# Ten or eleven of 26 edge columns on TensorE in place of seven or eight, and one feature-major scan in place of sixteen

**Trace summary.** How to read it: one execution, slowest core, us unless ns; L and a number is a source line. 1 busy time by engine, 2 the same in 40 slices (tenths; PEclk the granted TensorE clock), 3 DMA queues, 4 the chain that set the end, 5 groups by cost and what they waited for, 6 DMA issues and landing times.

```text
span 17324.4 us, 141150 instructions
## 1 busy us (share of the span) xinstructions
PE 9109.6 (53%) x35402; PEld 7254.5 (42%) x35402; DVE 6803.1 (39%) x15074; ACT 4875.2 (28%) x5919; POOL 9399.4 (54%) x9892
## 2 busy tenths in 40 slices
PE   3555555555255555555544555555555366666664
PEld 2444444444144444444433444444444255555553
DVE  3444444444344444444443444444444222222222
ACT  1222222222122222222222222222222233333331
POOL 4555555555645555555554555555555566666565
PEclk7666677777577777777776666677777677777776
DMA  2222222222122222222222222222222111111111
GB/s 70 66 67 65 66 66 66 65 66 67 35 74 66 67 65 66 66 66 65 66 57 62 67 65 66 66 65 65 66 67 64 26 33 31 31 33 31 32 32 22
DMA packets 656277, 988.74 MB, mean 57 GB/s; under 512 B 220256, under 2 KB 413057, under 8 KB 655992
## 3 DMA queue, kind: packets, MB, share of 16 engines
q0 software_dynamic: 316416, 549.56, 14.9%
q1 hardware_dynamic: 339832, 438.86, 8.4%
HBM read 858.23 MB, written 129.43 MB: 57 GB/s over the span
## 4 chain that ended last, share of the span: by engine, by line
PE 30%; issue 25%; DVE 24%; another core or an unknown queue 18%; POOL 1%; DMA 1%; DVEq 1%; ACT 0%; ACTq 0%; SPq 0%; POOLq 0%
PE pY L643 24%; DVE msg L800 9%; DVE gathered L225 8%; DVE run L828 4%; PE pY L645 4%; DVE xe L743 2%; PE pY L663 1%; POOL gathered L467 1%; DMA edge_w<-in_edge_w 0%; DVEq L193 0%; DMA conv_table<-rows 0%; PE pT L663 0%; DVEq L845 0%; PE pY L409 0%
## 5 line engine op out<-in xcount | busy, mean ns | idle before, releaser
L643 PE MATMUL pY<-part,hot_key 128*128 128x400 f32 x28768 | 8031.3, 429 | 6815.6 <-issue 4076.2
L467 POOL DMA_INDIRECT gathered<-conv_table,idx x7068 | 6716.5, 950 | 6145.2 <-DVE idx L845 3948.1
L643 PEld LDWEIGHTS pY<-part,hot_key 128*128 128x128 f32 x28768 | 6586.7, 238 | 7225.0 <-issue 4326.5
L743 DVE TENSOR_REDUCE xe<-pY 128x16 f32<-128x400 f32 x3596 | 1970.4, 571 | 9589.0 <-remote 5299.6
L467 POOL DMA_INDIRECT gathered<-max_table,idx x2232 | 2116.3, 948 | 1413.3 <-DVE idx L845 722.1
L514 ACT ACTIVATE apart<-keys,zone_lane 128x1024 f16<-128x1024 f16 x1984 | 2164.3, 1138 | 610.6 <-PE pY L645 304.6
L519 ACT ACTIVATE hot_key<-apart 128x1024 fp32r<-128x1024 f16 x1984 | 1989.2, 1043 | 123.2 <-issue 92.3
L719 ACT COPY pT<-attr 128x152 f32<-128x152 f32 x372 | 107.5, 289 | 6552.2 <-DVEq L778 6515.5
L645 PE MATMUL pY<-near_mask,not_near 128*128 128x400 bf16 x3596 | 1476.1, 410 | 444.8 <-issue 444.3
L800 DVE TENSOR_REDUCE msg<-gathered 128x304 f32<-128x2736 f32 x744 | 1564.6, 2103 | 25.5
L828 DVE TENSOR_TENSOR_SCAN run<-same,run,msg 128x26 f32<-128x26 f32 x7936 | 1482.8, 261 | 1.4 <-DVE msg L800 0.8
(11 more groups left out here) (119 smaller groups left out, 1588.7 us busy)
## 6 DMA issues: line engine op xcount, KB each, us to landing
keys<-key_rows SPq DMA_DIRECT2D x496, 256.0 KB
nears<-near_rows SPq DMA_DIRECT2D x496, 256.0 KB
gathered<-conv_table,idx POOLq DMA_INDIRECT x7068
scanned<-run SPq DMA_DIRECT2D x496, 208.0 KB
attr<-in_attr SPq DMA_DIRECT2D x372, 104.0 KB
gathered<-max_table,idx POOLq DMA_INDIRECT x2232
conv_table<-rows SPq DMA_DIRECT2D x42, 504.0 KB, 3.2
gathered<-scanned,idx POOLq DMA_INDIRECT x392
```

Of the source, the lines that this page charges most:

```text
L467: e.indirect_dma_start(out=G[s][:, t, 0:width], out_offset=None, in_=table[:, :], in_offset=bass.IndirectOffsetOnAxis(ap=idx[s][:, t:t + 1 ...
L643: e.matmul(pG[bank], hot_key[s][:, z, at:at + P], part[:, z * NEAR:(z + 1) * NEAR, :], start=(z == 0 and k == 0), stop=False)
L743: e.tensor_reduce(xe[s][:, j * D:(j + 1) * D], pG[j % BANKS].rearrange("p (r d) -> p d r", d=D), AX.X, ALU.max).then_inc(s_pick.sem, 1)
```

**Old kernel.**

- time, median of 3: 17317.65 us (17316.96 to 17322.73)
- profiled execution: 17326.29 us, span 17324.4 us
- granted TensorE clock, mean: 0.717
- TensorE busy: 9109.6 us (53%)
- VectorE busy: 6803.1 us (39%)
- ScalarE busy: 4875.2 us (28%)
- GpSimd busy: 9399.4 us (54%)
- chain that ended last: PE 30%, issue 25%, DVE 24%, another core or an unknown queue 18%

**Reference program.**

```python
def _nnconv(x, src, dst, edge_attr, ew, eb, rw, rb):
    W = (edge_attr @ ew + eb).reshape(edge_attr.shape[0], x.shape[1], rw.shape[1])
    xj = x[src]
    msg = jnp.einsum('ei,eio->eo', xj, W)
    agg = jax.ops.segment_sum(msg, dst, num_segments=x.shape[0])
    return agg + x @ rw + rb

h = jnp.maximum(_layernorm(x, axis=-1), 0.0)
# L0: three _nnconv; after the first two a batch norm and a relu, after the third a relu; then h @ pred_w + pred_b
x = x + L0(h, edge_index, edge_attr_8)
h = jnp.maximum(_layernorm(x, axis=-1), 0.0)
# L1: the maximum over the edges of each node, then a linear layer
msg = h[src] * edge_weight1
x = x + jax.ops.segment_max(msg, dst, num_segments=12500) @ W.T + b
```

**Patch.** TensorE takes 10 columns of 26 in the convolutions (was 7) and 11 in the maximum stage (was 8), so GpSimd gathers 16 and 15. The ten columns are transposed and multiplied by the edge weights in two lots of five. The messages are kept feature-major, 16 rows of 26; VectorE adds the value carried from the chunk before to the first column by one instruction, and then makes one scan over all 416 elements, with flags that are zero at the first column. ScalarE repeats the flags for the 16 features and turns the scanned chunk back to edge-major before it is stored. The picks of the next chunk are spread between the products and sums.

```diff
-TP_CONV, TP_MAX = 7, 8
+TP_CONV, TP_MAX = 10, 11
 TP_KEYS = max(TP_CONV, TP_MAX)
+TH = TP_CONV // 2
+LOTS = ((0, TH), (TH, TP_CONV))
+PIECES = [(k, min(3, TH - k)) for k in range(0, TH, 3)]
...
+        same_first = sb("same_first", [P, CHUNKS])
...
-        msg = sb("msg", [P, T, D])
+        msg = sb("msg", [P, D, T])
+        flags = slots(sb, "flags", [P, D, T], BF16)
...
+        scan = [r[:, :, :].rearrange("p b c -> p (b c)")[:, 0:D * T].rearrange("p (d t) -> p d t", t=T) for r in rows]
...
-        pE = [pY[0][:, 0, 0:3 * ROW], pY[0][:, 1, 0:3 * ROW], pT[0][:, P:P + 2 * ROW]]
+        pE = pY[0]
...
-            e.tensor_tensor(same[:, 1:STREAM], dst[:, 1:STREAM], dst[:, 0:STREAM - 1], ALU.is_equal)
+            step(e, e.tensor_tensor(same[:, 1:STREAM], dst[:, 1:STREAM], dst[:, 0:STREAM - 1], ALU.is_equal))
+            firsts = same[:, :].rearrange("p (c t) -> p c t", t=T)[:, :, 0]
+            step(e, e.tensor_copy(same_first[:, :], firsts))
+            e.memset(firsts, 0.0).then_inc(s_init.sem, 1)
...
-            def pe_turn(e, c):
+            def pe_turn(e, c, half):
                 if is_max:
                     return
-                gate(e, "pe", s_pick, number(c) * tp + (tp + b_pick))
-                e.transpose(pT[0][0:tp * D, 0:P], xe[c[1]][:, 0:tp * D], ident[:, :]).then_inc(s_xt.sem, 1)
-
-            def pe_product(e, c):
+                a, b = LOTS[half]
+                gate(e, "pe", s_pick, number(c) * tp + (b + b_pick))
+                e.transpose(pT[0][0:TH * D, 0:P], xe[c[1]][:, a * D:b * D], ident[:, :]).then_inc(s_xt.sem, 1)
+            def pe_product(e, c, half):
                 if is_max:
                     return
-                gate(e, "pe", s_xeT, number(c) + (1 + b_xeT))
-
-                gate(e, "pe", s_multiplied, number(c) + b_mul)
-                for q, (k, m) in enumerate(lots):
-                    ins = e.matmul(pE[q][:, 0:m * ROW], xeT[:, :], edge_w[:, k * ROW:(k + m) * ROW],
+                gate(e, "pe", s_xeT, number(c) * 2 + (half + 1 + b_xeT))
+                gate(e, "pe", s_multiplied, number(c) * 2 + (half + b_mul))
+                for q, (k, m) in enumerate(PIECES):
+                    ins = e.matmul(pE[:, q, 0:m * ROW], xeT[:, :], edge_w[:, k * ROW:(k + m) * ROW],
                                    start=True, stop=True)
                 ins.then_inc(s_prod.sem, 1)
...
             def pe_body(e, c1, c2):
-                for j in range(HEAD, tp):
+                for j in range(HEAD, HEAD + 3):
+                    pe_step(e, c1, j)
+                pe_turn(e, c1, 0)
+                pe_step(e, c1, HEAD + 3)
+                pe_product(e, c1, 0)
+                for j in range(HEAD + 4, tp):
                     pe_step(e, c1, j)
                 if c2 is not None:
                     pe_hots(e, c2)
                     for j in range(2):
                         pe_step(e, c2, j)
-                pe_turn(e, c1)
+                pe_turn(e, c1, 1)
                 if c2 is not None:
-                    for j in range(2, HEAD):
-                        pe_step(e, c2, j)
-                pe_product(e, c1)
+                    pe_step(e, c2, 2)
+                pe_product(e, c1, 1)
+                if c2 is not None:
+                    pe_step(e, c2, 3)
...
-            def act_turn(e, c):
+            def act_turn(e, c, half):
                 if is_max:
                     return
-                gate(e, "act", s_xt, number(c) + (1 + b_xt))
-                gate(e, "act", s_prod, number(c) + b_prod)
-                e.copy(xeT[:, :], pT[0][0:tp * D, 0:P]).then_inc(s_xeT.sem, 1)
+                gate(e, "act", s_xt, number(c) * 2 + (half + 1 + b_xt))
+                gate(e, "act", s_prod, number(c) * 2 + (half + b_prod))
+                e.copy(xeT[:, :], pT[0][0:TH * D, 0:P]).then_inc(s_xeT.sem, 1)
             def act_factors(e, c):
                 i, s = c
                 gate(e, "act", loaded[s], i * 16 + 16)
-                gate(e, "act", s_multiplied, number(c) + b_mul)
                 if is_max:
+                    gate(e, "act", s_multiplied, number(c) + b_mul)
                     e.copy(pA[:, 0:T], attr1[s]).then_inc(s_factors.sem, 1)
                 else:
-                    e.copy(pA[:, 0:tg * EF], attr[s][:, 0:tg, :].rearrange("p t f -> p (t f)"))
-                    e.copy(pe_attr[s][:, :, 0:EF], attr[s][:, tg:T, :]).then_inc(s_factors.sem, 1)
-
-            def act_body(e, c1, c3):
+                    gate(e, "act", s_multiplied, number(c) * 2 + (b_mul - 1))
+                    e.copy(pe_attr[s][:, :, 0:EF], attr[s][:, tg:T, :]).then_inc(s_pe_factors.sem, 1)
+                    gate(e, "act", s_multiplied, number(c) * 2 + b_mul)
+                    e.copy(pA[:, 0:tg * EF], attr[s][:, 0:tg, :].rearrange("p t f -> p (t f)")
+                           ).then_inc(s_factors.sem, 1)
+            def act_flags(e, c):
+                i, s = c
+                gate(e, "act", s_scan[s], i + b_scan[s])
+                e.copy(flags[s][:, :, :], same[:, bass.ds(number(c) * T, T)].unsqueeze(1).to_broadcast([P, D, T])
+                       ).then_inc(s_flags[s].sem, 1)
+            def act_store(e, c):
+                i, s = c
+                gate(e, "act", s_scan[s], i + (b_scan[s] + 1))
+                gate(e, "act", s_runfree[s], i + b_rf[s])
+                e.copy(run[s][:, :, :], scan[s][:, :, :].rearrange("p d t -> p t d")).then_inc(s_run[s].sem, 1)
+            def act_body(e, c, c1, c3):
                 act_factors(e, c1)
-                act_turn(e, c1)
+                act_flags(e, c1)
+                act_turn(e, c1, 0)
+                if c is not None:
+                    act_store(e, c)
+                act_turn(e, c1, 1)
...
+            def lot_product(e, c, half):
+                i, s = c
+                if half == 0:
+                    gate(e, "dve", s_pe_factors, number(c) + (b_pefac + 1))
+                gate(e, "dve", s_prod, number(c) * 2 + (half + 1 + b_prod))
+                g4 = G[s][:, :, :].rearrange("p t (d f) -> p t d f", f=FB)
+                for q, (k, m) in enumerate(PIECES):
+                    at = LOTS[half][0] + k
+                    ins = tt(e, g4[:, tg + at:tg + at + m, :, :],
+                             pE[:, q, 0:m * ROW].rearrange("p (t d f) -> p t d f", d=D, f=FB),
+                             pe_attr[s][:, at:at + m, :].unsqueeze(2).to_broadcast([P, m, D, FB]), ALU.mult)
+                ins.then_inc(s_multiplied.sem, 1)
...
-                def all_read():
-                    e.sem_inc(s_multiplied.sem, 1)
-                    e.sem_inc(s_free[s].sem, 1)
+                def first_row():
+                    by, join = (ALU.add, ALU.max) if is_max else (ALU.mult, ALU.add)
+                    return mark(e.scalar_tensor_tensor(msg[:, :, 0], scan[1 - s][:, :, T - 1],
+                                                       same_first[:, bass.ds(n, 1)], msg[:, :, 0], by, join))
+                def flat(t):
+                    return t[:, :, :].rearrange("p d t -> p (d t)")
+                def rows_of(a, b):
+                    return msg[:, :, a:b].rearrange("p d t -> p t d")
...
                     by = pA[:, 0:T].unsqueeze(2).to_broadcast([P, T, D])
-                    m_g = mark(tt(e, msg[:, 0:tg, :], g[:, 0:tg, 0:D], by[:, 0:tg, :], ALU.mult))
+                    m_g = mark(tt(e, rows_of(0, tg), g[:, 0:tg, 0:D], by[:, 0:tg, :], ALU.mult))
                     need(m_g)
                     pool_columns_read()
+                    next_picks(4)
                     gate(e, "dve", s_pick, n * tp + (tp + b_pick))
-                    m_p = mark(tt(e, msg[:, tg:T, :], xe[s][:, 0:tp * D].rearrange("p (t d) -> p t d", d=D),
+                    m_p = mark(tt(e, rows_of(tg, T), xe[s][:, 0:tp * D].rearrange("p (t d) -> p t d", d=D),
                                   by[:, tg:T, :], ALU.mult))
+                    next_picks(5)
                     need(m_p)
-                    all_read()
+                    e.sem_inc(s_multiplied.sem, 1)
                 else:
                     g4 = g[:, :, :].rearrange("p t (d f) -> p t d f", f=FB)
@@ -798,44 +869,38 @@
                     def total(a, b):
                         return mark(e.tensor_reduce(
-                            msg[:, a:b, :].rearrange("p t d -> p (t d)"),
-                            g[:, a:b, :].rearrange("p t (d f) -> p (t d) f", f=FB), AX.X, ALU.add))
+                            rows_of(a, b), g[:, a:b, :].rearrange("p t (d f) -> p t d f", f=FB), AX.X, ALU.add))
                     m_g = mark(tt(e, g4[:, 0:tg, :, 0:EF], g4[:, 0:tg, :, 0:EF],
                                   factors.unsqueeze(2).to_broadcast([P, tg, D, EF]), ALU.mult))
                     need(m_g)
                     m_tg = total(0, tg)
                     need(m_tg)
                     pool_columns_read()
-
-                    gate(e, "dve", s_prod, n + (1 + b_prod))
-                    for q, (k, m) in enumerate(lots):
```

(102 more changed lines are left out.)

**Estimate beforehand.** The prediction took a cross-engine loop of gathers, late picks, sums and next indices as the bound. From 17318 us it took 372 convolution chunks at 2.33 us and nothing in the maximum stage: 16450 us, 8 in 10 between 15250 and 17600.

**Effect.** Run time went down by 3.9%.

The changed kernel takes 16650.8 us (median of 8 runs, 16602.81 to 16682.02) against 17323.41 us before on the same chip: a ratio of 0.9608, 95% interval 0.9595 to 0.9621.

A forecast was written before the change was run, and what follows sets the result against it.

The forecast's parts named there:

- The loop: Each chunk: gathers start on VectorE's indices, picks stall until after the last gather; convolution period 34.03 us, maximum stage 28.08 us.
- The price of three more columns: Convolutions: extra TensorE work takes about half the gain, leaving a period near 31.7 us, 2.33 us saved per chunk.
- if the loop stayed as it is: Both stages: with only the gather and first-sum savings, periods of 29.8 and 24.3 us, time 15280 us.
- TensorE's 24 more matmuls: Convolution chunk: 24 matmuls more at 0.287 us each on TensorE's path, 6.9 us more work.
- TensorE busy for some 26 us of a chunk: Convolutions: TensorE's busy time after the change would be some 26 of 29.8 us.
- three more columns to cost what three fewer gathers save: Maximum stage: no gain expected, as eleven columns meet a shorter loop; three gathers are 3.75 us.
- the strongest way to the other side: Both stages: columns caught up after gathers at about 2.6 us each, giving 18330 us; slower was given 0.22.
- TensorE running out of instructions while gathers are under way: Both stages: the stall is one of instruction supply, with TensorE's 43% more instructions running dry during gathers.
- The sixteen scans: VectorE, each chunk: their short instructions lay in its stalled time, so removing them counted for nothing.

**Why the prediction was right in its time and wrong in three of its terms.**

**The main cause.** In this part a run is the gathers of one chunk, the rest is what follows them until the next run starts, a column is a set of nine matmuls on TensorE, and a pick is VectorE's reduction of one such result. The change made the kernel 3.9% faster because the run of each convolution chunk got 3.1 us shorter (23.54 to 20.47 us), while the rest stayed as long as it was (10.45 and 10.62 us): 1079 us over 372 chunks. The maximum stage took back 278 us and all else 42 us, which leaves the 759 us between the two profiled spans.

**The loop was read rightly.** The prediction took a chunk to be a run of gathers plus a fixed rest, because VectorE's picks wait until the run is over and the next indices come only after them. With three gathers fewer in the kernel before, and nothing in their place, the time fell by 1861 us, and 496 chunks times three gathers of 1.25 us are 1860.

**The price of three more columns was smaller than forecast in the convolutions.** The prediction put a convolution chunk at 29.8 us if the loop stayed as it is, let TensorE's 24 more matmuls add 1.9 us to that, and so reckoned with 2.33 us saved a chunk; 2.90 us were saved, and the columns with the rest of the change cost 1.3 us. Half of that is in the run, which got 3.07 us shorter and not 3.75, mostly because the fourth gather takes 1.44 us where it took 0.95 before (0.96 with sixteen scans in place of the one). The other half is in the rest, which did not get shorter although the first sum fell from 3.00 to 2.56 us. The prediction also reckoned with TensorE busy for some 26 us of a chunk; it was busy for 22.9 us, after 18.4. Its granted clock in the first convolution was 0.86 of full speed after and 0.71 before, and in the kernel before it stood idle for about 7 us of each chunk, waiting for a pick behind the sums. That these two made the price smaller is not shown apart.

**In the maximum stage the price was put too low.** The prediction expected three more columns to cost what three fewer gathers save, 3.75 us. They and the new scan cost 6.0 us (24.3 us a chunk without the gathers, on the same footing, 30.3 after). The rest doubled, from 5.83 to 11.67 us, because columns that are not done when the run ends are computed behind it, before the next indices. Counted in the two traces over all chunks, 0.99 columns end in that time before the change and 3.03 after. With eight columns again and all else changed, the rest fell back to 6.67 us and the whole kernel to 0.9445 of the time before; with eleven columns as the only change, the rest was 11.03 us. So the columns are the greater part of this loss, some 155 us of it; the new scan's arrangement cost 96 us when it was made alone, and some 27 us are left over.

This is the mechanism that the prediction named as the strongest way to the other side, columns caught up after the gathers at 2.6 us each. It came true in the maximum stage alone: 2.04 columns more for 5.84 us, 2.9 us each. In a convolution the time behind the run is longer and VectorE spends 5 us of it multiplying and summing; there 3.92 columns end in it in place of 1.96, and it grew by 0.17 us. The reason that it gave there for the waits, TensorE running out of instructions while gathers are under way, is not borne out. The page of the profile before counts 29 packets of instructions in the whole execution:

```profile
q8 instruction: 10, 0.16, 0.0%
q14 instruction: 19, 0.16, 0.0%
```

In the first convolution, from 247 to 4466 us, the last of them starts at 370 us, and VectorE still waits for 7 us or more at one pick in every chunk.

**The sixteen scans were not free.** The prediction counted nothing for taking them away, since they stood before a wait. For seven columns this is so: the one scan made alone left a convolution chunk at 33.74 us, as before on that chip. For ten it is not: with sixteen scans put back the changed kernel took 1.0363 of the time before (1.0346 to 1.038), a convolution chunk took 34.39 us, and the whole gain was gone. In these runs the two parts of the change are worth something only together; ten columns with the old scans and the old order of the messages were not run. VectorE's time is not the reason, because the sixteen took only 0.74 us longer, and an added instruction of 1.50 us even took the changed kernel down to 0.9048, while fifteen small ones of 1.55 us in all took it up to 0.9987. With sixteen scans 4.9 picks were made during a run and 4.1 behind it, with one scan 6.9 and 2.1. Why fewer come through during the run stays open.

**The errors partly cancelled.** The convolutions gave 212 us more than forecast and the maximum stage took 278 us that were not forecast. To that extent it is luck that the profiled span, 16565.5 us, is so near the 16450 us of the prediction; the timed median is 83 us higher than the profiled run.

**What to carry to other kernels.**

When an engine waits at the same place in every turn of a loop, ask first which run of work ends just before the wait does, and price a change by the length of that run and by the work that is left behind it; here three gathers were worth their 3.75 us when nothing took their place, and three columns with the new scan cost 1.3 us a chunk in one stage and 6 us in another. In these stages, work moved to an idle engine was cheap only where the time behind the run had room for it: choose the number of columns for each stage by itself (eight in the maximum stage with ten in the convolutions took 0.9445 of the time before, in place of 0.9608). And try two changes apart before you call one of them free.

**What the runs showed of the hardware.**

TensorE's results reach VectorE late while GpSimd issues gathers. In the kernel before, the last matmul of a column is recorded as done at 2032.77, and the pick that waits for it starts 10.3 us later, although VectorE was idle from 2033.04:

```profile
2032.43 0.34 PE L645 MATMUL pY<-near_mask,not_near 128*128 128x400 bf16 x1
...
2043.05 0.57 DVE L743 TENSOR_REDUCE xe<-pY 128x16 f32<-128x400 f32 x1 [10.01 <-remote]
```

The last picks come through some 3 us after the last gather of the run (19 gathers from 2022.09 at 1.25 us end at 2045.5, the pick starts at 2048.76), and with one gather a chunk no pick was late. The Trainium skill, "Perfetto Trace Analysis", section "Tensor Engine Instruction (MATMUL, LD_WEIGHTS)", says that the end shown for a matmul is computed from its size and not observed, and that the signal follows later. The trace agrees that the signal can come later: it shows a gap of 10 us between the shown end and the start of the instruction that waited for nothing else.

The signals themselves are late, and not only the matmuls. The trace also holds the times at which TensorE's signals rose. For four columns of this run whose ends are shown at 2032.78, 2034.42, 2037.76 and 2047.05, they rose at 2043.03, 2048.74, 2048.92 and 2049.02. The last three are 0.28 us apart. With one gather a chunk no two of 3594 signals were less than 1.63 us apart, so the nine matmuls of a column were not done in the 0.1 to 0.2 us between two of these; the first of such a group had been held back after its column was done. In the kernel before 991 of the 3053 signals that the trace holds rose less than 0.5 us behind the one before. After its signals stop, TensorE goes on until 2039.15, and then starts one matmul in 2.1 to 2.8 us until 2048.66. What in the gathers holds the signals back, no run here shows.

The wait does not start at a fixed time. Measured from the start of a run's first gather to the recorded end of the first column whose pick came late, it started after 9.9 us in the convolutions before, 7.0 us in those after, 6.7 us with sixteen scans and 11.6 us with the one long instruction added (means of 366 to 368 chunks, with late taken as more than 0.5 us). No rule that fits all of them was found.

A feature-major scan of 416 elements took 1.01 us; sixteen of 26 on the same rows took 1.75 us together. The gather beside the one scan took 1.44 us in the mean of the convolutions, the one in the same place beside sixteen 0.96 us.
